# One fused transformer kernel: three edits between its stages, and a new order of work and new step lags on four engines in its last stage

## The chip, the core and the metric

The kernel runs on one core of one Trainium2 chip. The metric is the device time of one execution in microseconds (us). Five engines run their own instruction streams: TensorE (PE), VectorE (DVE), ScalarE (ACT), GpSimd (POOL) and SyncE (SP, which here only starts transfers). A stream is worked off in its written order, and streams meet only at semaphores: an instruction that waits holds up everything behind it on its engine.

## The reference, cut to what matters

```python
x = x + tanh(g_xattn[0]) * attention_with_low_rank_terms(layernorm(x), ctx, ctx)
x = x + tanh(g_ffn[0]) * moe_top2_of_8_last_expert_wins(layernorm(x))
x = x + tanh(g_xattn[1]) * linear_attention(layernorm(x), ctx, ctx)   # no softmax
x = x + tanh(g_ffn[1]) * quantized_mlp(x)     # its own layernorm, 8-bit codes, GELU

def linear_attention(q, k, v):
    return q/sqrt(S) @ ((k/sqrt(S)).T @ v)

def quantized_mlp(x):        # act_quant: scale each row by 127 / max|row| and round
    h = layernorm(x) * gamma + beta
    h = gelu(act_quant(h) @ wq1 / scales + b1)
    return act_quant(h) @ wq2 / scales + b2
```

x is 32 batches of 100 tokens by 256; ctx is 32 batches of 361 keys by 256; the hidden width is 1024.

## The kernel before

The 3200 tokens are NT = 25 tiles of 128 rows, held in the SBUF tile X. The work has a start (weights are folded together) and three stages.

**Start.** PE multiplies the low-rank factors of Q, K and V (the loop at L621, banks 0, 1 and 7 of PSUM). DVE adds them to the weights; PE multiplies the sums (L630), spreads the row scales to batches (`scales_by_band`, L664), forms the first query tile (`q_tile(0)`, L674) and the first scores (L683).

**Stage 1** runs over the 32 batches: softmax attention, routing of the tokens to experts.

**Stage 2** runs over 32 slots of 128 tokens, each with one expert. Some slots at the end are empty: PE then takes the `Else` branch, with no product, but ACT and DVE do their work of the slot anyway. DVE writes the slot's output from PSUM at L1511 (here called y), which waits for PE's `y_done`. GpSimd's loop ends with waits for the slots' outputs in DRAM, and the gathers of stage 3 follow.

**Stage 3** runs in steps, and each piece of a tile's work has a lag: `tile_at(step, lag)` is tile step - lag. For tile t the chain is:

- GpSimd gathers the rows of the slot outputs and adds them to X (L604). DVE takes their statistics, bn3 (L1581, L1584); GpSimd makes the scale (L580, L582, L588; `ve3`, `rs3`, `nb3`); ACT normalizes (L1087); PE transposes (L653).
- For each of the 32 batches PE makes the scores (`scores3`, L860) and weighs the rows (`weigh_rows3`, L870), with copies on ACT between. `due(step, quarter, shift)` puts a batch in a quarter of a step. SP loads the batch's context (745 KB, `load_ctx3`, L452) into a ring of 8 buffers.
- PE turns the result back (L891), DVE adds it to X (x3, L1603), takes statistics (bn4, L1606, L1609), GpSimd makes the scale (ve4 at L591, rs4 at L593), while DVE forms h0a (L1616). h0b (L1624) needs rs4 and h0a. Row maximum (amx, L1578) and scale (L1587, L1597) follow.
- ACT makes codes (L1072), PE turns them (L850), ACT copies (L1082), PE makes the first product f1 (L909), DVE scales it and adds the bias (hb, L1632), ACT does GELU (L1066), DVE the maximum of 1024 columns (amh, L1600) and the scale, ACT the codes (L1102), PE turns them, ACT copies (L1077), PE makes the second product (L922), DVE the output (L1593), SP stores it. GpSimd adds a bias to X on the side (xb, L601).

All orders are written out by hand; no scheduler is involved. `keep_busy(n)` (L613) issues n small matmuls whose result nobody reads.

Of the kernel before, what the change touches and what calls it, by code (L numbers as in the profile page):

```python
# [75 lines left out]
def flamingo_kernel(nc, x, xT_in, ctx_pack, small, w_qk, w_vo, low, gate, w1m, b1m, w2m, b2m, w1l, b1l, w2l, b2l, gamma, beta, out):  # L76
# [8 lines left out]
    with ExitStack() as stack:  # L85
# [393 lines left out]
        def _(pool):  # L479
# [96 lines left out]

            for step in range(STEPS3):
                if (t := tile_at(step, 3)) is not None:
                    pool.wait_ge(mv3_ready, t + 1)
# [14 lines left out]
                if (t := tile_at(step, 9)) is not None:  # L594
                    pool.wait_ge(h1s_done, t + 1)
                    gp.tensor_scalar(inv2[:, t:t + 1], amh[:, t, 1:2], wdq[:, 1:2], 1.0, ALU.mult, ALU.mult).then_inc(inv2_ready, 1)
                if (t := tile_at(step, 9)) is not None:
# [4 lines left out]
                if (t := tile_at(step, 0)) is not None:  # L602
                    ge(pool, yg_in[t % 2], 16 * (t // 2))
                    gp.indirect_dma_start(X[:, t, 0:D], None, y_dram,  # L604
                                          bass.IndirectOffsetOnAxis(pos_u[:, t:t + 1], 0), compute_op=ALU.add).then_inc(yg_in[t % 2], 16)

        @block.tensor
        def _(pe):
# [9 lines left out]
            pe.wait_ge(low_in, 16)  # L618
            for i, bk in enumerate((0, 1, 7)):
# [5 lines left out]
            keep_busy(16)  # L625
# [178 lines left out]
            def step2(g, j):  # L804
# [21 lines left out]
                if before:  # L826
# [4 lines left out]
                    else:  # L831
# [47 lines left out]
            for step in range(STEPS3):  # L879
                batches(step, 0)  # L880
# [5 lines left out]
                if (t := tile_at(step, 3)) is not None:  # L886
                    pe.wait_ge(oT_ready, last_batch(t) + 1)
                    ge(pe, x3_ready, t)
                    at0 = P * t % TR
                    for c in range(KC):  # L890
                        last = nc.tensor.transpose(PS[:, 3, c * P:(c + 1) * P], oT[:, c, at0:at0 + P], ident)  # L891
                    last.then_inc(tB_done, 1)
                batches(step, 2)
# [9 lines left out]
                batches(step, 3)  # L903
# [8 lines left out]
                if (t := tile_at(step, 0)) is not None:  # L912
# [778 lines left out]
```

## Time and profile before

| | |
|---|---|
| three runs without a profile | 602.75 us median (600.62 to 602.82) |
| the profiled execution | 595.07 us, of which the span from its first to its last instruction is 593.3 us |
| PE busy | 553.1 us, 93% of the span |
| DVE busy | 350.6 us, 59% |
| ACT busy | 304.2 us, 51% |
| GpSimd busy | 200.7 us, 34% |
| granted TensorE clock, mean | 0.991 |

The shares are over the whole span. In stage 3 all of PE, DVE and ACT are busy over 85% of the time, so the shares say little about it; its own windows do. The span divides into the start (0 to some 24 us), stage 1 (to 171 us), stage 2 (to some 399 us) and stage 3 (from the first transpose at 402 us to the end).

### The profile page before, as it was taken

How to read it: one execution, taken by the hardware profiler on the slowest of the kernel's cores; microseconds unless marked ns; L12 is line 12 of the kernel's file. 1: busy time of each engine (PE TensorE's matmuls, PEld its weight loads, DVE VectorE, ACT ScalarE, POOL GpSimd, SP SyncE). 2: the span in 40 equal slices, each digit the busy share in tenths (PEclk: the TensorE clock that was granted, in tenths of full speed). 3: DMA queues.
4: the chain of work that ended last, by engine and by line, in shares of the span. 5: the costliest groups of instructions: out<-in, count | busy, mean ns of one | idle time of the engine just before them, and what ended most of it. 6: DMA issues, size and time to landing. Idle time of an engine off the chain costs nothing.

```text
span 593.3 us, 13274 instructions
## 1 busy us (share of the span) xinstructions
PE 553.1 (93%) x4184; PEld 488.3 (82%) x4185; DVE 350.6 (59%) x1082; ACT 304.2 (51%) x801; POOL 200.7 (34%) x381
## 2 busy tenths in 40 slices
PE   9999999999999999999999999939789999999876
PEld 7788888888888889999999999928678878788755
DVE  2575556577766843333333333342788888888884
ACT  1344544553333233333333333343688888888875
POOL 3112210011351111211111111136677777776432
PEclk9999999999999999999999999979999999999999
DMA  8987699887148736111111111159865666752001
GB/s 308 386 350 282 244 269 355 252 275 205 56 160 280 316 146 238 37 37 36 37 38 40 36 36 36 40 156 349 304 181 152 188 188 194 192 150 45 19 19 36
DMA packets 33010, 98.89 MB, mean 167 GB/s; under 512 B 3849, under 2 KB 20144, under 8 KB 30016
## 3 DMA queue, kind: packets, MB, share of 16 engines
q1 hardware_dynamic: 22896, 86.41, 41.6%
q0 software_dynamic: 5264, 7.53, 6.5%
q10 hardware_dynamic: 4800, 4.31, 2.1%
q8 instruction: 28, 0.46, 0.3%
q14 instruction: 22, 0.18, 0.1%
HBM read 85.21 MB, written 13.02 MB: 166 GB/s over the span
## 4 chain that ended last, share of the span: by engine, by line
PE 75%; ACT 8%; DVE 7%; issue 4%; DMA 2%; POOL 1%; DVEq 1%; PEldq 0%; ACTq 0%; SPq 0%; POOLq 0%
PE PS L801 16%; PE PS L793 16%; PE PS L703 7%; PE PS L683 6%; PE PS L870 5%; PE PS L674 4%; PE PS L714 4%; PE PS L860 4%; PE PS L909 3%; PE PS L653 2%; ACT W2A L1066 2%; ACT W2A L1102 2%; ACT W2A L932 2%; DMA X<-slot_outputs,pos_u 1%; PE PS L692 1%
## 5 line engine op out<-in xcount | busy, mean ns | idle before, releaser
L1029 ACT ACTIVATE WK<-PS,WK 128x128 f32<-128x128 f32 x256 | 72.6, 371 | 146.5 <-PE PS L793 103.2
L793 PEld LDWEIGHTS PS<-WK 128*128 128x128 f32 x928 | 107.3, 192 | 3.1 <-issue 2.1
L793 PE MATMUL PS<-WK 128*128 128x128 f32 x928 | 109.0, 276 | 0.2 <-DVE WK L1456 0.2
L801 PE MATMUL PS<-W2A,WK 128*128 x464 | 105.5, 380 | 2.3 <-issue 1.6
L801 PEld LDWEIGHTS PS<-W2A,WK 128*128 128x128 f32 x464 | 85.9, 190 | 14.2 <-issue 3.7
L932 ACT ACTIVATE WK<-PS 128x200 f32<-128x200 f32 (+2 forms) x162 | 50.8, 340 | 79.3 <-PE PS L703 37.4
L1456 DVE COPY WK<-W1A 128x512 f32 x128 | 49.2, 428 | 37.5 <-PE PS L793 33.7
L1511 DVE SCALAR_TENSOR_TENSOR WK<-PS,tg,b_bc 128x256 f32<-128x256 f32 x32 | 15.5, 484 | 78.2 <-PE PS L801 71.2
L870 PE MATMUL PS<-W2A,W1A 128*128 128x100 f32 (+1 forms) x384 | 48.8, 277 | 3.5 <-ACT W2A L932 2.7
L870 PEld LDWEIGHTS PS<-W2A,W1A 128*128 128x128 f32 (+1 forms) x384 | 45.3, 191 | 5.8 <-ACT W2A L932 5.6
L932 ACT ACTIVATE W2A<-PS 128x200 f32<-128x200 f32 (+2 forms) x130 | 37.0, 323 | 23.1 <-PE PS L653 13.6
L539 POOL COPY idx_c<-tok_u 128x1 uint32 (+1 forms) x24 | 4.4, 184 | 126.8 <-DVE WK L1463 118.4
L604 POOL DMA_INDIRECT X<-slot_outputs,pos_u x25 | 41.4, 1656 | 17.0 <-issue 13.1
L860 PE MATMUL PS<-W2A,W1A 128*128 128x100 f32 (+1 forms) x384 | 45.7, 269 | 0.5 <-ACT W2A L932 0.5
L860 PEld LDWEIGHTS PS<-W2A,W1A 128*128 128x128 f32 (+1 forms) x384 | 42.9, 185 | 1.0 <-ACT W2A L932 0.9
L554 POOL TENSOR_TENSOR ve<-X,eps_t 128x1 f32<-128x1 f32 x25 | 4.8, 194 | 104.6 <-DVE X L1566 104.5
L1524 DVE TENSOR_REDUCE negmax<-PS 100x1 f32<-100x361 f32 x32 | 17.1, 533 | 35.3 <-PE PS L683 35.3
L1632 DVE SCALAR_TENSOR_TENSOR W2A<-PS,inv,W2A 128x1024 f32<-128x1024 f32 x25 | 31.9, 1278 | 3.7 <-PE PS L909 3.6
L909 PE MATMUL PS<-w1q,W2A 128*128 128x512 bf16 x100 | 25.8, 380 | 6.8 <-ACT W2A L1082 6.8
L1600 DVE TENSOR_REDUCE rt<-W2A 128x1 f32<-128x1024 f32 x25 | 30.3, 1212 | 2.5 <-ACT W2A L1066 2.4
L1102 ACT ACTIVATE W2A<-W2A,code_bias,rt 128x1024 f32<-128x1024 f32 x25 | 30.9, 1234 | 1.7 <-DVE rt L1620 1.6
L703 PE MATMUL PS<-WK,W2A 128*128 128x100 f32 (+1 forms) x240 | 30.9, 278 | 0.0
(263 smaller groups left out, 1025.9 us busy)
## 6 DMA issues: line engine op xcount, KB each, us to landing
W1A<-in_ctx_pack SPq DMA_DIRECT2D x44, 745.0 KB, 5.8
W2A<-in_ctx_pack SPq DMA_DIRECT2D x20, 745.0 KB, 6.0
W1A<-in_w1m SPq DMA_DIRECT2D x8, 1024.0 KB, 10.0
W2A<-in_w2m SPq DMA_DIRECT2D x8, 1024.0 KB, 10.3
slot_outputs<-WK ACTq DMA_DIRECT2D x32, 128.0 KB, 1.7
out<-W2A SPq DMA_DIRECT2D x25, 128.0 KB, 4.3
token_rows<-X SPq DMA_DIRECT2D x2, 1290.0 KB, 9.4
token_rows<-X SPq DMA_DIRECT2D x3, 645.0 KB, 8.7
```

The source lines that it names most:

```text
L604: gp.indirect_dma_start(X[:, t, 0:D], None, y_dram, bass.IndirectOffsetOnAxis(pos_u[:, t:t + 1], 0), compute_op=ALU.add).then_inc(yg_in[t ...
L683: last = mm(PS[0:S, SB[b % 2], 0:SK], qT[:, k, at0:at0 + S], ring1[b % RING][:, k * SK:(k + 1) * SK], start=(k == 0), stop=(k == KC - 1))
L703: last = mm(PS[:, 4, c * S:(c + 1) * S], ring1[b % RING][0:kn, at0:at0 + P], pT[0:kn, b % 2, k, :], start=(k == 0), stop=(k == 2))
L793: last = mm(PS[:, half, c * P:(c + 1) * P], w1s[k][:, cols], xsT[:, k, :], start=(k == 0), stop=(k == KC - 1))
L801: last = mm(PS[:, 4, 0:D], hT[:, c, :], W2[:, e, c, :], start=(c == 0), stop=(c == HC - 1))
L860: last = mm(PS[0:kn, 1, k * S:(k + 1) * S], ring3[b % RING3][:, c * SK + k0:c * SK + k0 + kn], xn3T[:, c, at0:at0 + S], start=(c == 0), st ...
L870: last = mm(PS[:, 2, c * S:(c + 1) * S], ring3[b % RING3][0:kn, at0:at0 + P], s1T[b % 2][0:kn, k, :], start=(k == 0), stop=(k == 2))
L909: last = mm(PS[:, 4 + half, :], xqT[:, k, :], w1q[:, k, half * 512:(half + 1) * 512], start=(k == 0), stop=(k == KC - 1))
L932: return nc.scalar.activation(dst, src, ACT.Copy, **kw)
L1029: last = nc.scalar.activation(hT[:, n, :], PS[:, half, c * P:(c + 1) * P], ACT.Relu, bias=b1s[:, r, n:n + 1])
L1102: nc.scalar.activation(hq[:, :], hg[:, t % 2, :], ACT.Identity, bias=code_bias[:, :], scale=amh[:, t, 2:3]).then_inc(hq_ready, 1)
L1456: last = v.tensor_copy(w1s[k][:, cols], W1[:, e, k, cols])
```

## The change

Three edits stand between stages.

1. Start: the third low-rank product moves behind `q_tile(0)`, `scales_by_band()` moves behind the first scores, and 16 filler matmuls become 12 and 6.
2. Empty slots of stage 2: PE's `Else` branch no longer waits for ACT's `hT0_ready` and `hT1_ready` before it releases `y_done`.
3. Entry of stage 3: SP loads context b = 2 to 7 only as the gather of tile last_tile(b) - 1 has landed, and the bias load comes behind b = 5. GpSimd makes the scale of tile 0 between gathers 1 and 2, that of tile 1 between gathers 2 and 3.

In stage 3 the instructions are the same ones. The order in a step and the lags change on PE, ACT, DVE and GpSimd, and the batches come a tenth of a step earlier (a little more for one copy). The core of the diff:

```diff
@@ SP
-            sp.dma_start(b1_bc, b1l.partition_broadcast(P)).then_inc(b1l_in, 16)
             for b in range(2, RING3):
+                t = last_tile(b) - 1
+                sp.wait_ge(yg_in[t % 2], 16 * (t // 2 + 1))
                 load_ctx3(b)
+                if b == 5:
+                    sp.dma_start(b1_bc, b1l.partition_broadcast(P)).then_inc(b1l_in, 16)
@@ GpSimd
+            gather(0)
+            gather(1)
+            norm_scale(0)
+            norm_shift(0)
+            gather(2)
+            norm_scale(1)
+            norm_shift(1)
+            gather(3)
             for step in range(STEPS3):
...
+                if (t := tile_at(step, 0)) is not None and t >= 4:
+                    gather(t)
...
+                if (t := tile_at(step, 2)) is not None and t >= 2:
+                    norm_scale(t)
@@ PE
+            pe.wait_ge(low_in, 16)
+            low_product(0, 0)
+            low_product(1, 1)
+            keep_busy(12)
...
-            scales_by_band()
+            keep_busy(6)
             q_tile(0)
+            low_product(2, 7)
...
                 if i < B:
                     scores(i)
+                if i == 0:
+                    scales_by_band()
...
                         with pe.Else():
                             ge(pe, y_ready, s)
-                            ge(pe, hT0_ready, s + 1)
-                            ge(pe, hT1_ready, s + 1)
                             pe.sem_inc(y_done, 1)
...
-                for b in due(step, quarter, 1.62):
+                for b in due(step, quarter, 1.52):
                     weigh_rows3(b)
-                for b in due(step, quarter, 1.1):
+                for b in due(step, quarter, 1.0):
                     scores3(b)
```

On DVE in a middle step of stage 3, before: one tile's round, from bn4's aggregation to the same place (mv3 and mv4 are the statistics, rs4 GpSimd's scale; `W2A<-PS,inv1,W2A` is hb, `W2A<-X,mv4,MN` h0a, `W2A<-W2A,rs4,MN` h0b).

```order
L1609 BN_AGGR mv4<-st 128x2
L1612 TENSOR_SCALAR rt<-rt 128x1
L1616 SCALAR_TENSOR_TENSOR W2A<-X,mv4,MN 128x256
L1620 RECIPROCAL rt<-rt 128x1
L1624 SCALAR_TENSOR_TENSOR W2A<-W2A,rs4,MN 128x256
L1632 SCALAR_TENSOR_TENSOR W2A<-PS,inv1,W2A 128x1024
L1578 TENSOR_REDUCE rt<-W2A 128x1
L1581 BN_STATS st<-X 128x6
L1584 BN_AGGR mv3<-st 128x2
```

The same place after the change, with the new line numbers:

```order
L1629 BN_AGGR mv4<-st 128x2
L1632 RECIPROCAL rt<-rt 128x1
L1636 SCALAR_TENSOR_TENSOR W2A<-X,mv4,MN 128x256
L1644 SCALAR_TENSOR_TENSOR W2A<-PS,inv1,W2A 128x1024
L1649 SCALAR_TENSOR_TENSOR W2A<-W2A,rs4,MN 128x256
L1653 TENSOR_REDUCE rt<-W2A 128x1
L1656 TENSOR_SCALAR rt<-rt 128x1
L1601 RECIPROCAL rt<-rt 128x1
L1604 BN_STATS st<-X 128x6
```

hb has moved between h0a and h0b. By the lags, bn3 beside x3(t) was that of tile t + 3 and is now that of tile t + 5.

On GpSimd in a middle step, before:

```order
L591 TENSOR_SCALAR ve4<-mv4 128x1
L593 TENSOR_TENSOR rs4<-ve4,nhalf 128x1
L596 TENSOR_SCALAR inv2<-rt,wdq 128x1
L601 TENSOR_TENSOR X<-X,MN 128x256
L604 DMA X<-slot_outputs,pos_u 128x256
L580 TENSOR_TENSOR ve3<-mv3,eps_t 128x1
L582 TENSOR_TENSOR rs3<-ve3,nhalf 128x1
L585 TENSOR_SCALAR inv1<-rt,wdq 128x1
L588 TENSOR_SCALAR nb3<-rs3,mv3 128x1
```

And after the change:

```order
L614 TENSOR_SCALAR ve4<-mv4 128x1
L616 TENSOR_TENSOR rs4<-ve4,nhalf 128x1
L621 TENSOR_TENSOR X<-X,MN 128x256
L587 TENSOR_TENSOR ve3<-mv3,eps_t 128x1
L589 TENSOR_TENSOR rs3<-ve3,nhalf 128x1
L593 TENSOR_SCALAR nb3<-rs3,mv3 128x1
L606 TENSOR_SCALAR inv1<-rt,wdq 128x1
L582 DMA X<-slot_outputs,pos_u 128x256
L611 TENSOR_SCALAR inv2<-rt,wdq 128x1
```

The gather (the row with DMA) now stands behind the three instructions of the first layernorm's scale and inv1, no longer ahead of them. In both orders it is the gather of tile t + 6 when ve4 is that of tile t.

On PE at the start of the kernel, before (L621 the low-rank products, L630 the product of the folded weights, L664 `scales_by_band`, L674 `q_tile(0)`, L683 the first scores):

```order
L621 MATMUL PS<-W1A 128x256 x6
L613 MATMUL PS<-ones_b 128x128 x16
L630 MATMUL PS<-W1A 128x256 x4
L648 MATMUL PS<-band,gate_sb 128x8 x2
L664 MATMUL PS<-rs,band 100x1 x8
L674 MATMUL PS<-W2A,MN 128x128 x4
L683 MATMUL PS<-W2A,WK 100x361 x2
```

And after the change:

```order
L640 MATMUL PS<-W1A 128x256 x4
L633 MATMUL PS<-ones_b 128x128 x12
L652 MATMUL PS<-W1A 128x256 x4
L670 MATMUL PS<-band,gate_sb 128x8 x2
L633 MATMUL PS<-ones_b 128x128 x6
L696 MATMUL PS<-W2A,MN 128x128 x4
L640 MATMUL PS<-W1A 128x256 x2
L705 MATMUL PS<-W2A,WK 100x361 x2
```

Two of the six low-rank matmuls stand behind the query tile, and the band product has left the piece ahead of the first scores.

## Rows read from the trace of the kernel before

**Rows 1.** The page: span, and busy us (share) xinstructions.
```profile
span 593.3 us, 13274 instructions
PE 553.1 (93%) x4184; PEld 488.3 (82%) x4185; DVE 350.6 (59%) x1082; ACT 304.2 (51%) x801; POOL 200.7 (34%) x381
```
**Rows 2.** Timeline of DVE: hb of tiles 1, 3, 19, 21, 22 (start, duration).
```profile
428.13 1.28 DVE L1632 SCALAR_TENSOR_TENSOR W2A<-PS,inv,W2A 128x1024 f32<-128x1024 f32 x1 [0.27 <-PE PS L909]
...
441.77 1.28 DVE L1632 SCALAR_TENSOR_TENSOR W2A<-PS,inv,W2A 128x1024 f32<-128x1024 f32 x1
...
550.91 1.27 DVE L1632 SCALAR_TENSOR_TENSOR W2A<-PS,inv,W2A 128x1024 f32<-128x1024 f32 x1
...
564.24 1.28 DVE L1632 SCALAR_TENSOR_TENSOR W2A<-PS,inv,W2A 128x1024 f32<-128x1024 f32 x1
570.58 1.27 DVE L1632 SCALAR_TENSOR_TENSOR W2A<-PS,inv,W2A 128x1024 f32<-128x1024 f32 x1
```
**Rows 3.** Busy time by window, tiles 3 to 19 of the last stage.
```profile
core 0: us, PE busy (x) PEld busy (x) DVE busy (x) ACT busy (x) POOL busy (x), PEclk, DMA share, GB/s
441.77:550.91 109.14, 101.76 (x917) 89.21 (x916) 94.26 (x240) 94.23 (x183) 78.45 (x144) 1.00 0.57 159
```
**Rows 4.** DVE's longest wait in that window: total us, times, longest.
```profile
DVE W2A L1624 <- POOL rs L593: 10.3, 16, 0.6
```
**Rows 5.** Timelines of DVE and of GpSimd, one tile.
```profile
473.53 0.18 DVE L1609 BATCH_NORM_AGGREGATE mv<-st 128x2 f32<-128x6 f32 x1
...
473.74 0.48 DVE L1616 SCALAR_TENSOR_TENSOR W2A<-X,mv,MN 128x256 f32<-128x256 f32 x1
...
474.95 0.49 DVE L1624 SCALAR_TENSOR_TENSOR W2A<-W2A,rs,MN 128x256 f32<-128x256 f32 x1 [0.65 <-POOL rs L593]
475.54 1.28 DVE L1632 SCALAR_TENSOR_TENSOR W2A<-PS,inv,W2A 128x1024 f32<-128x1024 f32 x1
...
473.80 0.48 POOL L591 TENSOR_SCALAR ve<-mv 128x1 f32<-128x1 f32 x1 [1.22 <-DVE mv L1609]
474.36 0.55 POOL L593 TENSOR_TENSOR rs<-ve,nhalf 128x1 f32<-128x1 f32 x1
...
475.12 0.90 POOL L601 TENSOR_TENSOR X<-X,MN 128x256 f32<-128x256 f32 x1
476.20 1.65 POOL L604 DMA_INDIRECT X<-slot_outputs,pos_u  x1 [0.17 <-issue]
477.79 0.28 POOL L580 TENSOR_TENSOR ve<-mv,eps_t 128x1 f32<-128x1 f32 x1
...
478.95 0.26 POOL L588 TENSOR_SCALAR nb<-rs,mv 128x1 f32<-128x1 f32 x1
```
**Rows 6.** Timelines of DVE and ACT at the last slots (y is L1511).
```profile
387.60 0.48 DVE L1511 SCALAR_TENSOR_TENSOR WK<-PS,tg,b_bc 128x256 f32<-128x256 f32 x1 [2.89 <-PE PS L801]
...
398.82 0.48 DVE L1511 SCALAR_TENSOR_TENSOR WK<-PS,tg,b_bc 128x256 f32<-128x256 f32 x1 [3.40 <-PEq L839]
...
396.23 2.18 ACT L1029 ACTIVATE WK<-PS,WK 128x128 f32<-128x128 f32 x8 [1.44 <-PEq L820]
```
**Rows 7.** Timelines at the entry of stage 3.
```profile
402.09 0.58 PE L653 MATMUL PS<-band,W2A 128*128 128x128 f32 x2
...
410.45 0.43 DVE L1581 BATCH_NORM_STATS2 st<-X 128x6 f32<-128x256 f32 x1 [9.27 <-DMA X<-slot_outputs,pos_u]
...
420.57 1.28 DVE L1632 SCALAR_TENSOR_TENSOR W2A<-PS,inv,W2A 128x1024 f32<-128x1024 f32 x1 [0.77 <-PE PS L909]
```
**Rows 8.** Gathers, issue to landing: of 401 to 420 us, then of 480 to 500 us.
```profile
DMA to landing us min/median/max: 8.0/8.2/8.9
...
DMA to landing us min/median/max: 3.8/3.9/6.9
```
**Rows 9.** Timeline of PE ahead of the first scores.
```profile
14.62 1.57 PE L664 MATMUL PS<-rs,band 128*100 128x1 f32 x16
...
17.66 1.46 PE L683 MATMUL PS<-W2A,WK 128*100 128x361 f32 x4 [0.47 <-ACT WK L932]
```

More of the change, by code:

```diff
@@ L593, in _ @@
                     gp.tensor_tensor(rs4[:, t:t + 1], ve4[:, t:t + 1], nhalf[:, :], ALU.pow).then_inc(rstd4_ready, 1)
[L594 to L597, printed above, removed]
+                if (t := tile_at(step, 7)) is not None:
                     if t == 0:
@@ L616, in _, with low_product @@
             keep_busy(32)
[L618 to L619 removed]
+            def low_product(i, bk):
                 for f in range(KC):
@@ L873, in batches @@
             def batches(step, quarter):
-                for b in due(step, quarter, 1.62):
+                for b in due(step, quarter, 1.52):
                     weigh_rows3(b)
-                for b in due(step, quarter, 1.1):
+                for b in due(step, quarter, 1.0):
                     scores3(b)
             for step in range(STEPS3):
+                if (t := tile_at(step, 1)) is not None:
+                    pe.wait_ge(xn3_ready, t + 1)
+                    ge(pe, xqT_ready, min(t - 3, NT))
+                    transposes(0, xn3, P, KC).then_inc(t31_done, 1)
+                if step in (NT + 5, NT + 6):
+                    keep_busy(14, 1)
+                if (t := tile_at(step, 7)) is not None:
+                    pe.wait_ge(hqT_ready, t + 1)
+                    ge(pe, out_ready, t)
+                    for c in range(HC):
+                        last = mm(PS[:, 7, 0:D], hqT[:, c, :], w2q[:, c, :], start=(c == 0), stop=(c == HC - 1))
+                    last.then_inc(f2_done, 1)
+                    if NT - 3 <= t < NT - 1:
+                        keep_busy(10, 1)
                 batches(step, 0)
@@ L885, in _ @@
                     turn_codes(6, hq, HC).then_inc(th_done, 1)
[L886 to L893, printed above, removed]
                 if step == NT + 3:
@@ L902, in _ @@
                         keep_busy(14, 1)
-                batches(step, 3)
+                if (t := tile_at(step, 3)) is not None:
+                    pe.wait_ge(oT_ready, last_batch(t) + 1)
+                    ge(pe, x3_ready, t)
+                    at0 = P * t % TR
+                    for c in range(KC):
+                        last = nc.tensor.transpose(PS[:, 3, c * P:(c + 1) * P], oT[:, c, at0:at0 + P], ident)
+                    last.then_inc(tB_done, 1)
+                batches(step, 2)
                 if (t := tile_at(step, 4)) is not None:
@@ L911, in _ @@
                     last.then_inc(f1_done, 1)
-                if (t := tile_at(step, 0)) is not None:
-                    pe.wait_ge(xn3_ready, t + 1)
-                    ge(pe, xqT_ready, min(t - 3, NT))
-                    transposes(0, xn3, P, KC).then_inc(t31_done, 1)
-                if step in (NT + 4, NT + 5):
-                    keep_busy(14, 1)
-                if (t := tile_at(step, 6)) is not None:
-                    pe.wait_ge(hqT_ready, t + 1)
-                    ge(pe, out_ready, t)
-                    for c in range(HC):
-                        last = mm(PS[:, 7, 0:D], hqT[:, c, :], w2q[:, c, :], start=(c == 0), stop=(c == HC - 1))
-                    last.then_inc(f2_done, 1)
-                    if NT - 3 <= t < NT - 1:
-                        keep_busy(10, 1)
+                batches(step, 3)
                 if step < 3:
@@ L1073, in _ @@
                                          scale=amx[:, t, 2:3]).then_inc(xq_ready, 1)
-                if (t := tile_at(step, 6)) is not None:
-                    act.wait_ge(th_done, t + 1)
-                    ge(act, f2_done, t)
-                    nc.scalar.activation(flat(hqT[:, :, :]), bank_h(6, HC * P),
-                                         ACT.Identity, bias=code_zero[:, :]).then_inc(hqT_ready, 1)
+                batches(step, 0)
+                batches(step, 1)
                 if (t := tile_at(step, 4)) is not None:
```

117 lines of the change are left out of this document (62 added, 55 removed).

## The prediction

> **What bounds the kernel now.** I read the page first, then hb's starts in the timeline, the busy time by window, the waits, and last the timeline of one tile. The page gives the span, 593.3 us, and PE busy for 93% of it [rows 1]. A share over the whole span says nothing about the last stage, where nearly all the change is. There hb, one instruction per tile, is the pulse. From tile 3 to tile 19 its start moves from 441.77 to 550.91, 109.14 us for 16 tiles, so 6.82 us per tile; from tile 1 to tile 21 it is 136.1 us for 20 tiles, the same pace [rows 2].
>
> Who sets the 6.82? In those 109.14 us PE is busy 101.76, which is 6.36 per tile; DVE and ACT are busy 94.3 each, 5.89 per tile [rows 3]. By shares PE looks like the bound, yet it is not full: 7.4 us are idle. DVE waits 10.3 us for rs4 of GpSimd, once for each of the 16 tiles, 0.65 us each [rows 4]. Outside that wait its instructions stand nearly end to end, so its own round is (109.14 - 10.3) / 16 = 6.18 us plus the 0.65 wait. The timeline shows why: bn4's aggregation ends at 473.71, GpSimd needs until 474.91 for ve4 and rs4, DVE has only h0a and a tiny instruction to put in between, and h0b starts at 474.95. hb, 1.28 us long, comes only behind it [rows 5]. So the last stage runs at DVE's round with a hole in it, and PE's 6.36 lies just below.
>
> **The change, part by part.**
>
> *The start.* Counting PE's order, `scales_by_band` (1.57 us) and one low-rank product leave the piece ahead of the first scores or move within it, and PE's 0.47 us wait for the query copy [rows 9] is filled by the low-rank product. But what is moved still runs on PE, only behind the first scores or the query tile, and two more fillers run. On DVE the first row maximum stands behind the copy of the band product and four tiles of statistics, so it comes later; what needs its result (the first transposed probabilities) stands behind three more PE groups. I gain the 0.47, pay 0.2 for the two fillers and allow as much for DVE: 0, with -0.5 and +0.5 as ends. The moved wait of SP (its fifth context load waits for the third low-rank product, behind it the next xT load) stands ahead of loads needed only some batches later.
>
> *Empty slots.* y stands at 387.60 for the last real slot and at 398.82 for the last empty one [rows 6]: three empty slots, 3.7 us each. The last y waits 3.40 us for PE, whose release waits for ACT's eight activations (396.23 plus 2.18 is 398.41) [rows 6]. Without that wait y needs only the y before it. It still needs PE's passage through the `Else` branches, some tenths of a microsecond. I take 3.2 us of the 3.4. It does not shorten DVE's weight copies in the two slots before, where the same wait held y by a few tenths. Behind y stand the statistics of tile 0, its scale, ACT's normalization and PE's first transpose at 402.09 [rows 7]. In the new order that scale stands between gathers 1 and 2, so nothing else holds it: the transpose comes about 3 us earlier, near 399.
>
> *The entry.* Does this 3 us survive? DVE waited 9.27 us for gather 3 [rows 7], because gathers took 8.0 to 8.9 us from issue to landing while seven loads of 745 KB were under way, and 3.8 us when they had the queues to themselves [rows 8]. The paced loads shorten gather 3. Against this, x3(0) now stands behind bn3 of tile 5, before behind bn3 of tile 3. With gather 3 landing near 407.5 (issue 401.3 plus some 6, between the two rows), gather 5 is issued then and lands between 411.5 (3.9) and 415.7 (8.2). x3(0) stood at 412.3, so the chain to hb(0), at 420.57 now [rows 7], starts between 1 us earlier and 3.5 later. PE, however, has its transposes and scores 3 us ahead, and hb(1) no longer waits for rs4's hole. For hb(1), now at 428.13, I take 1.1 us earlier: the ends are 3 earlier (all of the first transpose's lead) and 1.5 later.
>
> *The pace.* hb moves between h0a and h0b. rs4 ends 1.17 us after h0a's start (474.91 against 473.74) [rows 5]; hb would then start 0.4 us after h0a's start and last 1.28, so it ends 0.5 us behind rs4. The hole is filled and DVE's round is 6.18. Then PE's 6.36 is the floor. It will not be met: PE and DVE are then 0.2 us apart, a tile has 1 or 2 batches (32 in 25 tiles), and neither can run more than about a microsecond ahead, since hb(t) needs f1(t), and f1(t+1) needs hb(t) out of the way. What is late next is bn3. It follows two tiles further ahead, and the gather stands behind four small instructions that take 479.21 - 477.79 = 1.4 us [rows 5]. Before, the gather started 2.7 us after bn4's aggregation (476.20 against 473.53); without inv2 and with the four it starts some 3.9 after. bn3 of that tile comes one round and 2.9 us after the same point (h0a, hb, h0b, row maximum and three short ones): 6.5 + 2.9 - 3.9 = 5.5 us of lead. A gather of 3.9 us is hidden, one of 6.9 [rows 8] would hold DVE for 1.4 us. Of the three gathers of that window one was slow, which fits 32 context loads for 25 tiles that overlap only some. One in three is 0.45 us per tile, if nothing absorbed it, and would lift DVE's round to about 6.6. I take 6.55, a bit under the middle of 6.36 and 6.82: a saving of 0.27 for each of 20 tiles, 5.4 us. The ends are 6.36 (9.2 us saved) and 6.82 (nothing).
>
> Does hb beside GpSimd cost anything? ve4 takes 0.48 us and ends at 474.28, as h0a, which reads two operands from SBUF, ends at 474.22; hb keeps its 1.28 us while xb, begun at 475.12, still runs to 476.02 [rows 5]. But no row shows GpSimd arithmetic beginning inside hb, which is what rs4 would now do. The Trainium skill (SBUF — State Buffer, "Who interferes with whom") says that a DVE instruction with two SBUF inputs contends with a GpSimd instruction that reads SBUF, and one with at most one does not. hb reads PSUM and one SBUF tile, so by this rule it costs 0, which is the sum that I use; if hb did lock GpSimd out, the hole would stay and the sum would be the rival below. For h0a and ve4 the trace agrees (0.06 us apart at their ends).
>
> *The drain.* In the last tiles the pace is 6.34 (tile 21 to 22) [rows 2], DVE's chain with the 0.65 hole, and PE has less to do. For tiles 22 and 23 the hole goes fully, 1.3 us, and in the last tile's chain ACT copies PE's turned codes of the first product ahead of those of the second: 0.2. Together 1.5 us; the ends are 0.5 and 2.
>
> **Sum.** 0 - 1.1 - 5.4 - 1.5 = -8.0 us. The profiled execution took 595.07 us, 1.8 around its span of 593.3 [rows 1], and would take 587.1. The three unprofiled runs have a median of 602.75, 7.7 above it; I know of no reason why the change should touch this, so the prediction is 602.75 - 8.0 = 594.8 us.
>
> **Rivals.**
>
> - *The hole is filled and PE takes over almost fully.* For it: between f1 and the next turned codes PE always has two groups of batch products, about 2.6 us, so hb, GELU and the codes are hidden. Then 6.40 per tile, 8.4 saved, with the entry's 3 us kept: -13, 590.
> - *hb locks GpSimd out, or the hole is only traded for another wait* (the code chain f1, hb, GELU, xq, f1 is 5.2 us long at least). The pace stays 6.8, only the slots and drain gain: -2.5, 600.2. Against: the row on hb and xb.
> - *Gathers hold DVE: slower.* The lead is the round less 1.0 us (2.9 - 3.9 above), so if landings are longer, the round becomes the landing plus 1.0. It decides from a mean landing of 5.8 us, where that gives the 6.82 of now. At 6.3, a little under what the slow one took in the middle, the pace is 7.3: 20 x 0.48 = 9.6 us lost, 2.6 won elsewhere, +7, 609.8. Against: in the window read, the median is 3.9 and one in three is slow, and GpSimd's stream is otherwise the same.
> - *The edits do nothing measurable.* The slot edit saves only time that the entry then gives back, and PE's alternation eats the pace: -1, 601.8.
>
> **Chances.** My forecast (591.5 to 598) 0.5; PE fully the bound 0.2; the pace stays 0.12; nothing 0.08; slower 0.1. A measurement of this kernel tells 0.5%, 3 us, from no change. Faster by more: the first two, and a half of the third and a bit of the fourth, 0.79; within 0.5%: 0.12; slower by more: 0.09. The likeliest one's own range is 591.5 to 598; to leave out no more than two in ten I go from 588 (all ends but the start's together: -14) to 601 (the pace kept).
>
> **What would show it.** Right: DVE's wait for rs4 in the last stage gone; hb to hb near 6.55 in the middle, PE busy over 96% there; y of the last empty slot within 1.5 us of the one before it and the first transpose near 399; gather 3 landing in under 7 us. If DVE shows waits for gathers at bn3, their sum divided by the tiles is the term that I may have mis-sized. The forecast is wrong if rs4 starts only after hb, if PE waits for the turned codes or for hb in every tile, or if hb(1) comes later than 428 by more than the pace wins back. In the first 24 us, PE's third group of scores should start at the same time within 0.5 us.

## The result, and the profile after

| | before | after |
|---|---|---|
| median of the runs without a profile | 599.29 us (20 runs, 592.53 to 603.13) | 592.3 us (20 runs, 587.56 to 594.89) |
| ratio of after to before | 1 | 0.9918, 95% interval 0.9895 to 0.9941 |
| the profiled execution | 595.07 us | 592.94 us |
| its span | 593.3 us | 591.2 us |

The change makes the kernel 0.8% faster, 4.9 us by the ratio. The medians above lie 7.0 us apart, more than the ratio says, because they take in before's slow executions, which the ratio leaves out. The sum had said 8.0 us. The measured median of 592.3 us lies inside the forecast's range of 588 to 601 and 2.5 us under its 594.8. The two profiled executions differ by less, 2.1 us in their spans, and a ledger of that difference shows that the forecast's terms do not hold one by one:

| stretch | before | after | gained | forecast |
|---|---|---|---|---|
| start to y of the last real slot | 387.60 | 389.62 | -2.02 | 0 |
| from there to y of the last empty slot | 11.22 | 8.69 | 2.53 | 3.2 |
| from there to hb(1) | 29.31 | 38.09 | -8.78 | -2.1 (with the slots 1.1) |
| 20 tiles, hb(1) to hb(21) | 136.11 | 126.64 | 9.47 | 5.4 |
| hb(21) to the end | 29.06 | 28.16 | 0.90 | 1.5 |
| sum | 593.3 | 591.2 | 2.1 | 8.0 |

The page of after, beside [rows 1]: the busy times hardly differ, but the row PEclk (the granted clock of TensorE in 40 slices, in tenths) has dips in the second slice, in the 27th and 28th (the last slots) and in the 29th and 30th, at the entry of the last stage.

```profile
span 591.2 us, 13252 instructions
PE 554.7 (94%) x4163; PEld 492.7 (83%) x4187; DVE 351.1 (59%) x1082; ACT 305.5 (52%) x801; POOL 194.1 (33%) x381
PEclk9899999999999999999999999978789999999999
```

**The last stage.** The timeline of DVE, hb of tiles 1, 3, 19 and 21, beside [rows 2]:

```profile
436.40 1.28 DVE L1644 SCALAR_TENSOR_TENSOR W2A<-PS,inv,W2A 128x1024 f32<-128x1024 f32 x1 [1.65 <-PE PS L945]
...
447.90 1.28 DVE L1644 SCALAR_TENSOR_TENSOR W2A<-PS,inv,W2A 128x1024 f32<-128x1024 f32 x1
...
550.33 1.28 DVE L1644 SCALAR_TENSOR_TENSOR W2A<-PS,inv,W2A 128x1024 f32<-128x1024 f32 x1 [0.42 <-PE PS L945]
...
563.04 1.28 DVE L1644 SCALAR_TENSOR_TENSOR W2A<-PS,inv,W2A 128x1024 f32<-128x1024 f32 x1 [0.55 <-PE PS L945]
```

From tile 3 to tile 19 it is 102.43 us, 6.40 per tile (6.82 before), and from tile 1 to tile 21 6.33. The busy times of that window, beside [rows 3] (the columns are the same):

```profile
447.90:550.33 102.43, 98.09 (x903) 89.34 (x918) 93.96 (x239) 94.31 (x183) 73.20 (x144) 1.00 0.63 169
```

PE is busy 96% of it. The waits of about the same window (engine, line, releaser: total us, times, longest), beside [rows 4]: the wait for rs4 is gone, and what is left is small on PE, DVE and ACT. GpSimd's 20.4 us are waits for DVE's L1626, which stands just ahead of the aggregation (L1629) that GpSimd needs next anyway.

```profile
POOL inv L611 <- DVE rt L1626: 20.4, 17, 2.8
PEld PS L945 <- ACT W2A L1096: 3.4, 6, 0.6
PE PS L945 <- ACT W2A L1096: 3.4, 6, 0.6
DVE st L1604 <- DMA X<-slot_outputs,pos_u: 3.1, 5, 1.2
...
DVE W2A L1644 <- PE PS L945: 2.5, 6, 0.5
```

One tile on DVE and GpSimd, beside [rows 5]:

```profile
473.21 0.18 DVE L1629 BATCH_NORM_AGGREGATE mv<-st 128x2 f32<-128x6 f32 x1
473.31 0.13 DVE L1632 RECIPROCAL rt<-rt 128x1 f32<-128x1 f32 x1
473.43 0.48 DVE L1636 SCALAR_TENSOR_TENSOR W2A<-X,mv,MN 128x256 f32<-128x256 f32 x1
474.03 1.28 DVE L1644 SCALAR_TENSOR_TENSOR W2A<-PS,inv,W2A 128x1024 f32<-128x1024 f32 x1
475.23 0.48 DVE L1649 SCALAR_TENSOR_TENSOR W2A<-W2A,rs,MN 128x256 f32<-128x256 f32 x1
...
473.68 0.29 POOL L614 TENSOR_SCALAR ve<-mv 128x1 f32<-128x1 f32 x1
474.05 0.56 POOL L616 TENSOR_TENSOR rs<-ve,nhalf 128x1 f32<-128x1 f32 x1
474.59 0.63 POOL L621 TENSOR_TENSOR X<-X,MN 128x256 f32<-128x256 f32 x1
```

rs4 starts at 474.05, 0.02 us after hb, takes 0.56 (0.55 before), and is done while hb runs. h0b follows hb at once. hb keeps its 1.28 us, though rs4 and xb both run beside it. So hb does not lock GpSimd out, as the Trainium skill (SBUF — State Buffer, "Who interferes with whom") says of an instruction with one SBUF input.

**The entry.** DVE at the last slots and at x3(0), and PE, beside [rows 6, 7]:

```profile
396.31 0.47 DVE L1534 SCALAR_TENSOR_TENSOR WK<-PS,tg,b_bc 128x256 f32<-128x256 f32 x1
398.31 0.48 DVE L1534 SCALAR_TENSOR_TENSOR WK<-PS,tg,b_bc 128x256 f32<-128x256 f32 x1 [1.52 <-PEq L862]
...
417.77 0.43 DVE L1604 BATCH_NORM_STATS2 st<-X 128x6 f32<-128x256 f32 x1 [4.47 <-DMA X<-slot_outputs,pos_u]
418.12 0.47 DVE L1617 SCALAR_TENSOR_TENSOR X<-PS,tg,X 128x256 f32<-128x256 f32 x1
```

```profile
398.15 4.47 PE L633 MATMUL PS<-ones_b 128*128 128x128 bf16 x40 [3.34 <-PEq L862]
402.41 0.61 PE L675 MATMUL PS<-band,W2A 128*128 128x128 f32 x2
...
422.53 0.40 PE L873 MATMUL PS<-ident_h,W2A 128*128 128x128 f16 x2 [5.44 <-ACT W2A L1089]
```

x3(0) stands in the stream behind bn3 of tile 5, whose gather lands only just before 417.8. In before it stood behind bn3 of tile 3:

```profile
412.30 0.48 DVE L1603 SCALAR_TENSOR_TENSOR X<-PS,tg,X 128x256 f32<-128x256 f32 x1 [1.21 <-PE PS L891]
```

In after, from 402 to 442 us DVE waits for gathers five times:

```profile
DVE st L1604 <- DMA X<-slot_outputs,pos_u: 15.2, 5, 4.5
...
PE PS L873 <- ACT W2A L1089: 7.3, 2, 5.4
```

PE in turn is idle for 5.44 us. While it is idle the granted clock falls from 1.00 to 0.50, that is from 2.4 to 1.2 GHz, and it is still there when work resumes at 422.53 (columns as in [rows 3], the clock is the third number from the end):

```profile
416.00:418.00 2.00, 1.09 (x11) 0.92 (x9) 0.23 (x1) 0.00 (x0) 0.00 (x0) 1.00 1.08 348
418.00:420.00 2.00, 0.00 (x0) 0.00 (x0) 1.71 (x6) 0.00 (x0) 0.55 (x2) 0.98 0.92 233
420.00:422.00 2.00, 0.00 (x0) 0.00 (x0) 1.38 (x5) 0.13 (x1) 1.81 (x5) 0.50 0.96 358
422.00:424.00 2.00, 1.47 (x9) 1.48 (x9) 0.77 (x4) 1.80 (x5) 1.66 (x2) 0.50 1.00 373
424.00:426.00 2.00, 1.86 (x9) 1.79 (x10) 1.00 (x3) 0.10 (x1) 1.27 (x3) 0.50 0.99 387
```

**The start.** The timeline of PE from the first scores to the second, beside [rows 9]:

```profile
16.58 1.46 PE L705 MATMUL PS<-W2A,WK 128*100 128x361 f32 x4
17.87 1.49 PE L686 MATMUL PS<-rs,band 128*100 128x1 f32 x16
19.23 1.04 PE L775 MATMUL PS<-gT,W1A 128*128 128x8 f32 x8
20.12 3.33 PE L781 MATMUL PS<-W1A 128*128 128x256 f32 x8
23.24 1.32 PE L785 MATMUL PS<-og,W1A 128*128 128x8 f32 x8
24.41 1.14 PE L696 MATMUL PS<-W2A,MN 128*128 128x128 f32 x8
26.02 1.46 PE L705 MATMUL PS<-W2A,WK 128*100 128x361 f32 x4 [0.47 <-ACT WK L955]
```

The same eight records of 256-column products took 1.97 us before, 3.33 here, with the granted clock at 0.65 and 0.50 in 20 to 24 us. The second scores start at 26.02 instead of 24.00, and all of that 2.02 arrives at y of the last real slot.

### The profile page after: what moved, and what is told of

Read it like the earlier page. It is cut to its first block, busy times and chain, and to the rows that moved or that the text cites. A ratio compares the mean times of both kernels' runs of the same rounds, so it can differ in the third digit from the quotient of the medians.

```text
span 591.2 us, 13252 instructions
## 1 busy us (share of the span) xinstructions
PE 554.7 (94%) x4163; PEld 492.7 (83%) x4187; DVE 351.1 (59%) x1082; ACT 305.5 (52%) x801; POOL 194.1 (33%) x381
## 4 chain that ended last, share of the span: by engine, by line
PE 75%; DVE 8%; DMA 5%; issue 4%; ACT 3%; POOL 2%; DVEq 1%; ACTq 0%; PEldq 0%
PE PS L826 16%; PE PS L818 16%; PE PS L725 7%; PE PS L705 6%; DMA X<-slot_outputs,pos_u 5%; PE PS L893 4%; PE PS L883 4%; PE PS L696 4%; PE PS L736 4%; PE PS L945 3%; PE PS L913 2%; PE PS L873 2%; PE PS L714 1%; PE PS L738 1%; PE PS L675 1%
## 5 line engine op out<-in xcount | busy, mean ns | idle before, releaser
L893 PE MATMUL PS<-W2A,W1A 128*128 128x100 f32 (+1 forms) x384 | 49.7, 281 | 0.7 <-ACT W2A L955 0.7
L893 PEld LDWEIGHTS PS<-W2A,W1A 128*128 128x128 f32 (+1 forms) x384 | 47.5, 197 | 3.0 <-ACT W2A L955 1.3
L883 PE MATMUL PS<-W2A,W1A 128*128 128x100 f32 (+1 forms) x384 | 46.1, 270 | 1.5 <-ACT W2A L955 1.5
L883 PEld LDWEIGHTS PS<-W2A,W1A 128*128 128x128 f32 (+1 forms) x384 | 43.8, 187 | 4.2 <-ACT W2A L955 3.1
L955 ACT ACTIVATE W2A<-PS 128x200 f32<-128x200 f32 (+2 forms) x130 | 35.8, 324 | 16.9 <-PE PS L883 7.6
L873 PE MATMUL PS<-ident_h,W2A 128*128 128x128 f16 x250 | 19.6, 222 | 10.6 <-ACT W2A L1089 10.3
```

Of the source, the lines that this page charges most:

```text
L873: last = nc.tensor.transpose(bank_h(b_, n * P)[:, c * P:(c + 1) * P], codes(src, n * P)[:, c * P:(c + 1) * P], ident_h[:, :])
L883: last = mm(PS[0:kn, 1, k * S:(k + 1) * S], ring3[b % RING3][:, c * SK + k0:c * SK + k0 + kn], xn3T[:, c, at0:at0 + S], start=(c == 0), st ...
L893: last = mm(PS[:, 2, c * S:(c + 1) * S], ring3[b % RING3][0:kn, at0:at0 + P], s1T[b % 2][0:kn, k, :], start=(k == 0), stop=(k == 2))
L955: return nc.scalar.activation(dst, src, ACT.Copy, **kw)
```

## The experiments

Each was timed against before; the profile is one execution. Spans are compared with 593.3 and 591.2. The run of after has 20 timings, the others 6 or 12.

| run | ratio, 95% interval | span | hb(1) after the last y | us per tile, 1 to 21 |
|---|---|---|---|---|
| after | 0.9918, 0.9895 to 0.9941 | 591.2 | 38.09 | 6.33 |
| b1_hb_first | 1.0009, 0.9959 to 1.0059 | 594.7 | 29.32 | 6.84 |
| a6_hb_last | 1.0183, 1.0140 to 1.0225 | 605.3 | 40.32 | 6.95 |
| b3_dve_order | 1.0140, 1.0086 to 1.0193 | 605.4 | 29.88 | 7.18 |
| a3_lead3 | 1.0583, 1.0521 to 1.0644 | 635.3 | 35.10 | 8.58 |
| c1_old_pool | 1.0335, 1.0279 to 1.0390 | 612.5 | 30.78 | 7.86 |
| a7_lead4 | 0.9799, 0.9747 to 0.9852 | 586.6 | 34.88 | 6.26 |
| a4_no_pacing | 0.9975, 0.9944 to 1.0007 | 595.2 | 42.55 | 6.34 |
| a1_no_start | 0.9888, 0.9811 to 0.9965 | 585.6 | 38.02 | 6.28 |
| a2_start_fill | 0.9919, 0.9884 to 0.9953 | 589.8 | 37.89 | 6.33 |
| d1_lead4_fill | 0.9771, 0.9726 to 0.9817 | 581.9 | 31.15 | 6.26 |
| d2_lead4_gather2 | 0.9813, 0.9773 to 0.9853 | 587.4 | 34.76 | 6.28 |
| d3_all | 0.9777, 0.9724 to 0.9831 | 580.7 | 30.74 | 6.26 |

### Was it the hole? hb ahead of h0b in the kernel before

```diff
@@ DVE of before: the h0b block moves behind the hb block
-                if (t := tile_at(step, 3)) is not None:
-                    dve.wait_ge(rstd4_ready, t + 1)
...
+                if (t := tile_at(step, 3)) is not None:
+                    dve.wait_ge(rstd4_ready, t + 1)
```

> The kernel before with one swap: on VectorE hb stands ahead of h0b in each step, nothing else. Theory, the hole of 0.65 us per tile was the bound of the last stage: the waits of h0b for rs4 vanish, the pace from tile 3 to 19 goes from 6.82 to about 6.45, the time falls by 7 us (ratio 0.988). Rival, the whole new order on the four engines is needed for the pace, and the swap alone meets the next wait at once: pace 6.7, 2 us (0.997).

The ratio is 1.0009: nothing, so the theory was wrong. The waits of DVE and PE in tiles 3 to 19:

```profile
DVE W2A L1627 <- PE PS L909: 13.5, 16, 1.2
...
PE PS L909 <- ACT W2A L1082: 4.8, 5, 1.1
```

The wait for rs4 is gone, but 13.5 us of waits for the first product, one in each of 16 tiles, stand in its place (10.3 before). h0b now waits behind hb, and the codes, their turned copy, the next product and so the next hb wait behind h0b. The pace of 6.84 us per tile (6.81 in before) says that this loop has nearly the same round as the hole gave: the hole was one of two equal bounds. This is the rival "the hole is only traded for another wait", and in before's order it is true.

### The same swap undone in the new order

```diff
@@ DVE of after: the h0b block moves ahead of the hb block
+                if (t := tile_at(step, 5)) is not None:
+                    dve.wait_ge(rstd4_ready, t + 1)
...
-                if (t := tile_at(step, 5)) is not None:
-                    dve.wait_ge(rstd4_ready, t + 1)
```

> The change with hb behind h0b again on VectorE, nothing else. In the kernel before the reverse swap alone gave nothing (1.0009): the loop from hb to the next f1 took over at the same pace. Theory, in the new order that loop is short enough that VectorE is the bound, so the hole comes back in full: h0b waits 0.65 us or more for rs4 in each tile and the pace rises from 6.33 to 6.8 to 7.0, ratio 1.005. Rival, the hole is harmless as long as TensorE has slack: pace under 6.5, ratio under 0.995.

The pace of 6.95 is as the theory had it, the ratio is worse than its 1.005: 1.0183, which is 2.7% over after. The swap that is worth nothing alone is worth 16 us here. Two groups of DVE in tiles 3 to 19 (busy us, mean ns, idle before):

```profile
L1649 DVE SCALAR_TENSOR_TENSOR W2A<-PS,inv,W2A 128x1024 f32<-128x1024 f32 x17 | 21.6, 1272 | 0.0
L1641 DVE SCALAR_TENSOR_TENSOR W2A<-W2A,rs,MN 128x256 f32<-128x256 f32 x17 | 15.3, 902 | 12.4 <-POOL rs L616 12.4
```

The 0.73 us wait for rs4 per tile is back, and h0b itself takes 902 ns instead of 497: it now starts as GpSimd starts xb. Together 1.1 us per tile on DVE, of which 0.62 (6.95 against 6.33) shows in the pace. How this divides between the wait and the slower h0b is not shown.

### DVE's order without its two tiles of lead, three ways

b3 gives before the new order on DVE at the old lags; a3 gives after the old distance on DVE; c1 is a3 with GpSimd's stage 3 of before.

```diff
@@ b3: DVE of before, in the order of after (two of the pieces that move)
+                if (t := tile_at(step, 4)) is not None:
+                    dve.wait_ge(q1_done, t + 1)
+                    v.reciprocal(amx[:, t, 2:3], amx[:, t, 1:2]).then_inc(q2_done, 1)
...
@@ a3: DVE of after, every lag but that of bn3 less by 2
-                if (t := tile_at(step, 5)) is not None:
+                if (t := tile_at(step, 3)) is not None:
                     dve.wait_ge(tB_done, t + 1)
@@ c1: a3, and on GpSimd before's order
-            gather(0)
...
+                if (t := tile_at(step, 3)) is not None:
+                    pool.wait_ge(mv3_ready, t + 1)
```

> The kernel before with the change's order on VectorE alone, at the old lags (first statistics 3 tiles ahead of x3); the other engines as before. Moving hb alone left the pace at 6.84: VectorE then waited 13.8 us for f1 in 16 tiles instead of 10.3 for rs4. Theory, the loop that sets the pace is hb, h0b, row maximum, its scale, the codes of ACT, turning, copy, f1, hb, and in the kernel before bn3, its aggregation and the output stood inside it (1.1 us) beside the hole; with all of VectorE's new order both are out: the pace falls to 6.4 to 6.5 and the time by 6 to 8 us (0.988). Rival, TensorE and ACT need their new order as well: pace over 6.7, ratio 0.997 or more.

> The change with VectorE's first statistics only 3 tiles ahead of x3 again, as before, instead of 5 (all of its other lags less 2). Theory, the entry lost some 8 us because x3 of tile 0 stood behind the gathers of tiles 4 and 5 (VectorE waited 4.2, 4.4, 1.8 and 4.5 us for gathers, TensorE then 5.4 us for the first codes, after which its clock was 0.5 for 4 us): x3 of tile 0 comes at about 413 instead of 418, hb of tile 1 at 430 instead of 436, no dip, the time 4 to 6 us under that of the change (ratio 0.983). Rival, the entry is bound by how fast the gathers and context loads land, whatever stands behind them: hb of tile 1 within 2 us of 436 and the same time (0.992).

> The change with the whole last stage of GpSimd as in the kernel before (three gathers first, scale of the first layernorm at lag 3 ahead of the gather), and VectorE's new order at the old lags (first statistics 3 tiles ahead of x3). Theory, the pace comes from the order on VectorE, ACT and TensorE, and the loss at the entry from the lags and from GpSimd's new order: pace 6.3 to 6.4, last y to hb of tile 1 back near 30 us, ratio 0.977. Rival, GpSimd's new order is needed for the pace (its scale rs4 would come late behind the first layernorm's scale, inv1 and inv2): pace over 6.7, ratio 0.99 or more.

All three are slower than before, 1.014, 1.058 and 1.034, and all three theories were wrong. The longest waits of a3 in tiles 3 to 19:

```profile
POOL ve L587 <- DVE mv L1620: 57.1, 16, 4.2
ACT W2A L1101 <- POOL nb L593: 32.3, 16, 2.4
DVE W2A L1649 <- POOL rs L616: 27.4, 16, 1.7
```

In b3 ACT waits 12.7 us for nb3 in 16 tiles, in c1 29.9. The new order puts bn3's aggregation behind x3. With only three tiles between them, GpSimd's scale, ACT's normalization and PE's transposes for the tile to come are needed at once, and GpSimd, which takes ve3 ahead of the gather and of the next ve4, passes the delay to rs4 and back to DVE. The greater lead is what makes the new order possible; it is no side effect. No run gives before the lead alone, or the new order on PE and ACT alone, so that what these add to the pace is open.

### One tile of lead less

```diff
@@ DVE of after: every lag but that of bn3 less by 1 (for instance)
-                if (t := tile_at(step, 5)) is not None:
+                if (t := tile_at(step, 4)) is not None:
                     dve.wait_ge(tB_done, t + 1)
```

> The change with VectorE's first statistics 4 tiles ahead of x3 instead of 5 (its other lags less 1); with 3, GpSimd's scale of the first layernorm came to stand ahead of the statistics it needs, and the pace rose to 8.7 us per tile. Theory, that was an effect of the order on GpSimd and x3 of tile 0 behind two more gathers is what costs at the entry: the pace stays at 6.3, x3 of tile 0 moves from 418 to about 413, hb of tile 1 comes 4 to 5 us sooner after the last y (38.1 us in the change, so 33 to 34), the time falls to a ratio of 0.985. Rival, the entry is bound by the gathers and loads themselves: last y to hb of tile 1 stays over 37 us and the ratio at 0.992.

0.9799 with an interval that ends at 0.9852: it beats after as well, more than the theory's 0.985, and is the one change of a single thing that clearly helps. x3(0) now stands behind bn3 of tile 4, and comes 16.6 us after the last y instead of 19.8. PE's idle time ahead of L873 falls from 5.44 to 1.72 us. DVE's waits for gathers in the steady state, 3.1 us in after, are gone too: its first waits in tiles 3 to 19 are for products.

```profile
DVE W2A L1644 <- PE PS L945: 4.3, 10, 0.5
```

### The paced loads

```diff
+            sp.dma_start(b1_bc, b1l.partition_broadcast(P)).then_inc(b1l_in, 16)
             for b in range(2, RING3):
-                t = last_tile(b) - 1
-                sp.wait_ge(yg_in[t % 2], 16 * (t // 2 + 1))
                 load_ctx3(b)
-                if b == 5:
-                    sp.dma_start(b1_bc, b1l.partition_broadcast(P)).then_inc(b1l_in, 16)
```

> The change without the pacing of the context loads: SP issues the bias and contexts 2 to 7 at once, as before. Theory, the paced loads are what keeps the gathers at 6 to 7 us at the entry instead of 8 to 9, and with x3 of tile 0 behind gather 5 they are needed: gathers 3 to 6 take 8 to 9 us, last y to hb of tile 1 grows from 38.1 to 41 us or more, ratio 0.997. Rival, pacing only moves the same bytes later: within 1 us of the change, 0.992.

0.9975 against 0.9918: pacing is worth 0.6%, as the theory had it. From 398 to 441 us DVE waits 20.1 us for gathers in place of 15.9, and hb(1) comes 4.5 us later after the last y.

```profile
DVE st L1601 <- DMA X<-slot_outputs,pos_u: 20.1, 5, 10.1
```

### The start

```diff
@@ a1: the start of before
-            keep_busy(12)
+            low_product(2, 7)
+            keep_busy(16)
...
-            keep_busy(6)
+            scales_by_band()
             q_tile(0)
-            low_product(2, 7)
@@ a2: fillers around the moved product
                 if i == 0:
+                    keep_busy(8)
                     scales_by_band()
+                    keep_busy(8)
```

> The change without its edit of the start (three low-rank products together, band product ahead of the query tile, 16 fillers, as before). In the profile of the change the last real slot's y comes 2.0 us later than before, and the granted clock is 0.65 and 0.50 in the windows 20 to 22 and 22 to 24 us. Theory 1, the start edit causes this dip: without it no dip, y of the last real slot at 387.6 instead of 389.6, the time 2 us under that of the change (ratio to before near 0.988). Rival, the dip comes by chance in some executions of any of the kernels: no difference in time, ratio 0.992, and this kernel's profile may show the dip too.

> The change with 8 filler matmuls ahead of and 8 behind the band product that now stands behind the first scores. Theory 1 with its mechanism (in 17.9 to 20.1 us TensorE runs only products of 1 and 8 columns, one behind the other, and its clock then falls): the fillers (about 1 us) hold the clock at full speed, the second scores come 1 us earlier than in the change, time 1 us under it (0.990). Rival, the later place of the products is itself what costs (order, not clock): the clock may stay up but the time is 1 us over the change (0.993).

From the first scores to the second it is 6.34 us in before, b1 and d3 and 6.33 in a1, all with the old start. It is between 9.44 and 9.46 in after, a4, a6, a7, c1 and d1, and 11.66 in a3 and 10.44 in d2, where the clock stays low for longer. Of the 3.1 us between before and after, 1.4 are the moved band product itself and 1.7 the halved clock behind it. The first scores come earlier for it, but not by as much: 16.58 in after and 16.04 in d1 against 17.66 in before. With the fillers of a2 the clock stays at 1.00:

```profile
19.73 1.01 PE L777 MATMUL PS<-gT,W1A 128*128 128x8 f32 x8
20.60 1.97 PE L783 MATMUL PS<-W1A 128*128 128x256 f32 x8
```

and the second scores start at 24.83. But the old start is no protection. The fifth profile with it, b3, has the dip too, and 9.68 us from the first scores to the second:

```profile
20.00:22.00 2.00, 2.00 (x9) 1.42 (x7) 0.69 (x2) 0.00 (x0) 0.00 (x0) 0.50 0.96 399
22.00:24.00 2.00, 2.00 (x8) 1.73 (x8) 0.36 (x2) 0.82 (x3) 0.00 (x0) 0.50 1.01 408
```

Without fillers, all eight profiles with the new start have the dip, and one of the five with the old start. So the rival, that the dip comes by chance in any of the kernels, is true in part. Where the first low-rank products ran at the speed of before, the second scores come at 25.50 to 26.02 us with the new start (after, a4, a7, d1) against 24.00 to 24.43 with the old (before, b1, d3), a loss of 1 to 2 us. The timed ratios can't confirm it: 0.9888 and 0.9919 against 0.9918, with overlapping intervals, and d3, with the old start, is no faster than d1.

### The entry, on top of a7

```diff
@@ d1: PE, ahead of the first two codes
                 if (t := tile_at(step, 4)) is not None:
+                    if t == 0:
+                        keep_busy(36)
+                    if t == 1:
+                        keep_busy(30)
                     pe.wait_ge(xq_ready, t + 1)
@@ d2: GpSimd, gather 2 ahead of the scale of tile 0
             gather(1)
+            gather(2)
             norm_scale(0)
             norm_shift(0)
-            gather(2)
@@ d3: d1 and d2 together, with the start of before
```

> The change with VectorE's first statistics 4 tiles ahead (0.9799 in its own run), and fillers on TensorE ahead of its wait for the codes of tile 0 (36) and tile 1 (30). Theory, part of what the entry still loses is clock: TensorE idles 1.7 and some 2 us there, and the granted clock is then 0.66 to 0.92 in 416 to 424 and 0.70 to 0.88 in 428 to 436 us; with fillers the clock stays at 1.00, last y to hb of tile 1 goes from 34.9 to about 33, ratio 0.977. Rival, what the entry waits for is gathers and VectorE's chain, and the clock costs nothing there: 34.9 and 0.980.

> The same kernel with first statistics 4 tiles ahead, and on GpSimd gather 2 ahead of the scale of tile 0 instead of behind it, as in the kernel before. Theory, the gathers form a chain (each waits for the landing of the one two before it), and gather 2 was issued at 401.7 although gather 0 had landed by 399.4; it now goes 2 us sooner and the later ones with it: last y to x3 of tile 0 from 16.6 to 14.6, to hb of tile 1 from 34.9 to 33, ratio 0.977. Rival, gather 2 then runs beside the first context loads and lands no sooner, and tile 0's scale is held up: 35 to 36, ratio 0.982.

> All together: first statistics 4 tiles ahead, gather 2 first, fillers at the entry, and the start of the kernel before. If each theory holds, the sum is 0.980 less 0.3% for the gather, less 0.3% for the clock at the entry, less 0.2% for the dip at the start: 0.972. If only the lead matters: 0.980.

d1 has 0.9771 and a span of 581.9. Where a7 had the clock at 0.50 in 420 to 422 us, d1 has 1.00:

```profile
418.00:420.00 2.00, 2.00 (x27) 2.00 (x25) 1.25 (x5) 1.27 (x4) 1.65 (x1) 1.00 0.88 197
420.00:422.00 2.00, 2.00 (x18) 1.61 (x17) 1.47 (x3) 0.34 (x1) 1.70 (x4) 1.00 0.95 336
```

hb(1) comes 31.15 us after the last y instead of 34.88, 3.7 us gained in the profile. Of these, 0.5 are there when PE turns the codes of tile 0 (20.60 us after the last y, 21.08 in a7), and 3.2 follow, where a7 runs at the low clock. The intervals of d1 and a7 overlap, so that the timed runs do not tell the theory from its rival.

d2 gives nothing in time, 0.9813, and hb(1) moves by 0.1. The first half of its theory holds: x3(0) comes sooner, 14.0 us after the last y instead of 16.6. But the gather of tile 5 then waits 4.08 us for an earlier gather to land. GpSimd's rs4 of tile 0 stands behind it, and DVE waits for rs4:

```profile
DVE W2A L1649 <- POOL rs L616: 3.2, 1, 3.2
```

d3 is as good as d1, 0.9777, and not the 0.972 of the sum of the theories; nothing tells the two apart. The best versions are thus some 2.3% faster than before and 1.5% faster than after.

## Why the prediction was right, and where its terms were not

The direction and the main mechanism (the hole goes, the pace of the last stage is where the gain is) were right. That the total came out inside the range is in part luck. The pace gained 4.1 us more than its term, while slots and entry lost 7.4 more, the start 2.0 and the drain 0.6. The absolute 594.8 us also started from a median of three timings, 602.75; that of 20 is 599.29, and the 3.5 us between them hide that the saving was smaller than the 8.0 forecast.

**The pace, forecast 5.4 us, measured 9.5.** The mechanism held, the size did not: 6.33 us per tile, not 6.55. Two parts of that term failed.

- The gathers were to hold DVE for 0.45 us per tile. Their landings spread as feared (medians of 4.4 in 445 to 470 us and 5.9 in 500 to 545, up to 7.4), and the waits came to 3.1 us in 16 tiles, 0.19 each. About half of this was a real cost: a7, where these waits are gone, takes 6.31 us per tile from 3 to 19 against 6.40, 1.5 us in 16 tiles, and DVE waits 4.3 us for the first product there against 2.5.
- "PE's 6.36 is the floor" was wrong as a reading. PE's busy time for the same 16 tiles is 101.76 us in before [rows 3] and 98.86 in a7, whose pace is 6.31 (917 and 918 records; after has 98.09 in 903, so some are missing there). The same work thus shows 2.9 us less, 6.18 per tile, under another order, and the busy time of one kernel is no floor for another. Why it shrinks is not shown; the ends of PE's records are modelled.

From tile 3 to 19 the measured pace, 6.40, is that of the first rival, which had a chance of 0.2.

**The hole as the cause.** "The hole is filled and DVE's round is 6.18" argued from one wait. It is right only together with the rest of the order: b1 fills the hole and gains nothing, a6 opens it (and slows h0b) and loses 2.7%. The working had listed the code chain (f1, hb, GELU, xq, f1) under a rival as "5.2 us long at least", without the row order in which h0b and the row maximum stand in it. In before, that loop and the hole were equal bounds, and the new order together with the longer lead removes both. That the lags were part of it was not in the sum at all: they were priced only as a cost, of gathers and of a later x3(0), while b3, a3 and c1 show that the new order without the lead loses 1.4 to 5.8%.

**Slots and entry, forecast 1.1 gained, measured 6.25 lost.** The slots gave 2.5 of the 3.2. The last y still waits 1.52 us for PE's branch, which was taken as some tenths. The first transpose was to come near 399. It came at 402.41: ACT's normalization of tile 0 began only at 400.93, and PE had 40 fillers in front, which start behind its own branch and run from 398.15 to 402.4. The large miss is x3(0), forecast up to 3.5 us later than 412.3 and found at 418.12. I had put gather 5's landing between 411.5 and 415.7; it landed about 417.7. The gathers issued between 401 and 420 us took 4.1 to 7.3 us, in part shorter than before (8.0 to 8.9), as the pacing promised, but gather 3 was issued later (404.09 against 401.57) and gather 5 no earlier (410.45 against 410.70, where I had put it near 407.5). And the price of PE standing idle was left out: behind the 5.44 us PE works at 0.50 for some 4 us, and once more near 435. In d1 both stretches are at 1.00. a7 shows the cause of the late x3(0) by moving it: one bn3 fewer in front gives 3.2 us.

**The start, forecast 0, measured 2.0 lost in the profile.** "What is moved still runs on PE" left out that 1-column and 8-column products then stand next to each other. Behind them the clock falls in all eight profiles that have them so without fillers; with fillers around them (a2) it does not. b3 shows that this is not the only thing that brings the dip. The step that failed is thus the price 0 for the moved products. The sign named for it failed too: PE's third group of scores starts at 29.93 us against 27.91, not within 0.5.

**The drain, forecast 1.5, measured 0.9**, inside its ends of 0.5 and 2.

**hb beside GpSimd, priced at 0.** Right, by the rows of rs4 and hb above. For the counterpart see the last section.

With the ledger's numbers the total would be 2.1 us, and the timed ratio gives 4.9. The profiled execution of before had a mean granted clock of 0.991. Of the 51 timings of before that were taken beside the experiments, the 20 with a clock of 0.986 or more average 595.2 us and the 31 below it 599.7; all 20 of after lie between 0.967 and 0.980. So the ledger sets after against before at its best. I take the ratio for the total and the ledger for the places. Where before loses its clock in the other executions, and so how the start's 2 us divides over them, is open.

## What to carry to other kernels

A wait that ends last in each round is one bound; before costing its removal, follow the loop that goes through the same instructions and see what round it allows, since with two loops of equal length an edit to one of them alone can be worthless, as b1 was. In a hand-written pipeline the lag that gives the steady state its slack is paid for once at the entry, where the first result stands behind the deeper prefetch: try each value between the old one and the new. Where an engine must wait at such a place, work without effect ahead of its wait may keep its clock; in d1 it cost nothing that shows.

## What the hardware showed that was not expected

- **Contention in one direction or the other.** h0b reads two operands from SBUF. It takes 489 ns in before and 497 in after, but 902 in a6 and 906 in a3, where it starts once rs4 is done, together with xb of GpSimd. In the middle tiles xb starts first there, by 0.05 us. In before h0b starts first, 0.17 us ahead, and it was xb that paid, 854 ns on average against 674 in after, where hb, with one SBUF operand, runs beside it. The Trainium skill (SBUF — State Buffer, "Who interferes with whom") says that such a pair contends; the trace agrees, and shows that the one that starts second pays, here 0.2 us (xb) or 0.4 us (h0b). Moving hb ahead of h0b also moved h0b out from beside xb.
- **The clock fell on a busy engine.** In the start PE was busy without a break from 17.87 to 24 us, with 16 records of 1-column products and 8 of 8 columns ahead of the 256-column ones, and its granted clock was 0.65 and then 0.50 in 20 to 24 us. Eight fillers of 128 columns on each side kept it at 1.00 in a2. In b3, with the old start, it fell all the same.
- **The same products at two speeds under one granted clock.** The first low-rank products took 5.48 us for 12 records in before and 2.85 in a1, with the granted clock at 1.00 in both. The second scores come at 24.00 and 21.55 us, so that about 2.5 us of a profile's span depend on it; with the new start it is 1.7 (26.02 in after, 24.37 in a6). In the four profiles where they ran fast (a1, a6, c1, d2) the clock was at 0.50 in 9 to 11 us, behind them; in the others it stayed at 1.00 there. What decides it is open.
